# Adjacency converted evenly over a chunk into a bf16 scratch, diagonal chunks by needed columns, loops written out

**Trace summary.** The page is one execution under the profiler, slowest core; times in us unless marked ns, Lnnn a source line. Parts: engine busy times, 40 slices in busy tenths (PEclk is TensorE's granted clock), DMA queues, the critical chain, the costliest instruction groups (busy, mean ns, idle before and its releaser), DMA issues. The chain is left out here.

```text
span 2702.6 us, 67170 instructions
## 1 busy us (share of the span) xinstructions
PE 2450.8 (91%) x23425; PEld 1669.4 (62%) x23425; DVE 1788.6 (66%) x4586; ACT 1492.9 (55%) x2170; POOL 312.1 (12%) x364
## 2 busy tenths in 40 slices
PE   6990299989899999999969989999999999999999
PEld 3540298989898989899944434444444444444444
DVE  7888899989898989899955523333333444445553
ACT  3334678787878788888732224443444444444433
POOL 2213200000000000000000011111111212222331
PEclk9995699999999999999979999999999999999999
DMA  6113508172727262636211127666667778889996
GB/s 225 47 50 84 132 28 180 59 175 66 168 68 166 78 156 83 150 92 142 97 35 47 32 67 172 152 154 161 170 164 186 185 193 204 213 227 234 244 243 151
DMA packets 612752, 370.08 MB, mean 137 GB/s; under 512 B 416657, under 2 KB 539665, under 8 KB 610577
## 3 DMA queue, kind: packets, MB, share of 16 engines
q1 hardware_dynamic: 612624, 368.73, 53.8%
HBM read 213.39 MB, written 54.59 MB: 99 GB/s over the span
## 5 line engine op out<-in xcount | busy, mean ns | idle before, releaser
L789 PE MATMUL bank<-xs,mask 128*128 128x129 f16 (+1 forms) x16384 | 987.9, 221 | 168.1 <-DVE mask L915 167.9
L789 PEld LDWEIGHTS bank<-xs,mask 128*128 128x128 bf16 x16384 | 964.2, 98 | 191.8 <-DVE mask L915 144.4
L828 ACT ACTIVATE sign<-f2b,f 128x512 bf16<-128x512 f32 x1024 | 670.0, 713 | 151.6 <-DVE mask L915 144.1
L1441 PE MATMUL bank<-v,pT 128*128 128x512 f16 x3072 | 688.7, 379 | 0.4 <-DMA pT<-low_row 0.4
L915 DVE TENSOR_SCALAR mask<-sign,qm 128x512 bf16<-128x512 bf16 x2048 | 599.5, 346 | 48.4 <-issue 33.8
L1441 PEld LDWEIGHTS bank<-v,pT 128*128 128x128 f16 x3072 | 300.7, 98 | 342.4 <-DMA pT<-low_row 1.4
L1416 PE MATMUL bank<-hT 128*128 128x512 f16 x1728 | 402.0, 383 | 11.4 <-DVEq L1530 5.8
L905 DVE TENSOR_TENSOR sign<-sign,aT 128x1024 bf16<-128x1024 bf16 x512 | 349.8, 683 | 33.1 <-ACT sign L828 32.4
L1547 DVE CUSTOM_DVE_ANT_0 pr<-bank,neg 128x512 f32<-128x512 f32 x144 | 99.5, 691 | 403.7 <-PE bank L1416 336.8
L1481 ACT ACTIVATE e_row<-bank 128x512 f32<-128x512 f32 x112 | 66.9, 598 | 435.0 <-DVE cmax L1547 434.9
L1416 PEld LDWEIGHTS bank<-hT 128*128 (+1 forms) x1728 | 170.3, 99 | 217.0 <-issue 14.0
(11 more groups left out here) (136 smaller groups left out, 1495.8 us busy)
## 6 DMA issues: line engine op xcount, KB each, us to landing
stage<-in_adj_dram SPq DMA_DIRECT2D x128, 512.0 KB, 4.3
neg<-in_adj_dram SPq DMA_DIRECT2D x256, 256.0 KB, 3.4
e_scratch<-e_col SPq DMA_DIRECT2D x112, 256.0 KB, 2.7
x_in<-in_x_dram SPq DMA_DIRECT2D x8, 1024.0 KB, 7.6
y_scratch<-y_sb SPq DMA_DIRECT2D x32, 256.0 KB, 2.0
f2b<-f_scratch SPq DMA_DIRECT2D x32, 256.0 KB, 3.4
y<-y_scratch SPq DMA_DIRECT2D x8, 1024.0 KB, 5.7
x_scratch<-y SPq DMA_DIRECT2D x8, 1024.0 KB, 5.5
```

The source lines that it names most:

```text
L789: op = nc.tensor.matmul(slot(h % 2, i), mask[:, t4, br, it * P:(it + 1) * P], xs[:, h, bass.ds(q * 4 + t4, 1), br, pt, 0:XW].rearrange("p ...
L828: last = nc.scalar.activation(sign[:, q % 2 * 2 + u, j, :], f2b[:, h % 2, :], ACT.Sign, bias=k.f12[:, h, bass.ds(q * 4 + 2 * u + j, 1)])
L1441: last = nc.tensor.matmul(bank[6 + u][:], pT[:, g // 2, a, g % 2 * 4 + j, :], v[:, b, g * 4 + j, :], start=(g == 0 and j == 0 and a == b), ...
```

**Starting point.**

| what | before |
| --- | --- |
| median of 3 runs | 2703.12 us (2701.66 to 2703.98) |
| the profiled execution's own time | 2704.41 us |
| its span | 2702.6 us |
| PE (TensorE) busy | 2450.8 us, 91% |
| DVE (VectorE) busy | 1788.6 us, 66% |
| ACT (ScalarE) busy | 1492.9 us, 55% |
| POOL (GpSimd) busy | 312.1 us, 12% |
| DMA traffic | 370.08 MB, 137 GB/s on the mean |
| mean granted TensorE clock | 0.963 of full speed |

**Reference program.**

```python
def layer0(inputs, adjacency, ...):            # 4 heads of 128
    support = (inputs @ weight).reshape(N, H, D).transpose(1, 0, 2)
    logits = f1 + f2                           # [h, i, j], rank one before the leaky ReLU
    w = jnp.where(logits >= 0, logits, 0.2 * logits)
    mask = (w * adjacency) != 0
    attn = jax.nn.softmax(jnp.where(mask, w * adjacency, -1e30), axis=-1) * mask
    return einsum('hij,hjd->hid', attn, support) + bias + inputs @ proj_w + proj_b

def layer1(x, adj, ...):
    node_att = jax.nn.softmax(x @ node_w, axis=0)
    h = x @ edge_w
    e = jnp.where(adj > 0, h @ h.T, -9e15)     # symmetric before the mask
    return adj * (node_att * jax.nn.softmax(e, axis=1)) @ (x @ weight) + bias

x = layernorm(x + layer0(x, adj, ...))
x = layernorm(x + layer1(x, adj, ...))
```

**Modification.** The adjacency conversion writes a bf16 matrix to DRAM, adj_scratch. scale_support and attend0 store each converted pair there and turn 512 x 512 blocks ("quads", two pairs) from DRAM into aT. In attend0 the 16 conversions of the next chunk are placed 5, 2, 5 and 4 to heads 0 to 3, all before the chunk begins; all eight turns are issued in head 3. ScalarE's normalization of the chunk before comes at quad 7 of head 1 instead of quad 6. attend1 reads its masks from adj_scratch in bf16. Its diagonal chunk is computed only from the tile's own column on, and what lies left of that is read from the stored transposed logits, so the diagonal chunk's part right of the tile's own block is now transposed and stored too. The logit banks rotate over all computed chunks. The first half of the exponentials stays ahead of the saves and the second half comes after the first. The loops over chunks and over row tiles are written out; TensorE's loop over the quads of one head stays.

```diff
-    k.row_bf = over("row_bf", [P, 2, 2, IT, P], BF16, 2)
+    k.row_bf = over("row_bf", [P, 2, IT, 2 * P], BF16, 2)
...
+            def turn_quad(q):
+                for u in range(2):
+                    sp.wait_ge(bf_stored[u], q * 16 + 16)
+                sp.dma_start_transpose(k.aT[:, 4 * q:4 * q + 4, :], bf_dram[0:IC, q * IC:(q + 1) * IC]
+                                       ).then_inc(aT_in[q % 2], 16)
             for p in range(NT // 2):
                 sp.wait_ge(bf_done, p + 1)
-                sp.dma_start_transpose(k.aT[:, 2 * p:2 * p + 2, :].rearrange("q j (i n) -> q (j i) n", i=IT),
-                                       k.row_bf[:, p % 2, :, :, :].rearrange("q j i n -> q (j i n)")
-                                       ).then_inc(aT_in[p % 2], 16)
+                sp.dma_start(bf_r[:, 0, :, p * 256:p * 256 + 256], k.row_bf[:, p % 2, :, :]
+                             ).then_inc(bf_stored[p % 2], 16)
                 if p + 2 < NT // 2:
                     load_pair(p + 2)
+                if p >= 3 and p % 2:
+                    turn_quad(p // 2 - 1)
+            turn_quad(NT // 4 - 1)
...
+                    act.wait_ge(bf_stored[p % 2], p // 2 * 16)
+                nc.scalar.activation(k.row_bf[:, p % 2, :, :], k.stage[:, p % 2, :, :], ACT.Copy
+                                     ).then_inc(bf_done, 1)
             for t in range(NT):
                 high(t, t % 2)
             low(NT - 1, 1)
...
-    SIGN0, EDGE0, MASK0, FREE0, BF0, SUM0, Y0 = 17, 2, 7, 4, 2, 2, 1
-    EARLY = {1 + p * 7 // 4: p for p in range(NP) if 1 + p * 7 // 4 < NP}
-    LATE = {1 + p * 7 // 4 - NP: p for p in range(NP) if 1 + p * 7 // 4 >= NP}
+    SIGN0, EDGE0, MASK0, FREE0, SUM0, Y0 = 17, 2, 7, 4, 2, 1
+    PAIR_AT = ((1, 2, 4, 5, 7), (1, 3), (1, 2, 4, 5, 7), (0, 2, 4, 6))
+    PAIRS = [(h, q) for h in range(H) for q in PAIR_AT[h]]
+    assert len(PAIRS) == NP
...
-            def load_pair(c, p):
-                wait_apart(sp, s["bf_done"], (c - 1) * NP + p - 1 + BF0, passed[0])
-                sp.dma_start(stage[:, p % 2, :, :],
-                             adj_r[:, bass.ds(c, 1), :, p * 256:p * 256 + 256].rearrange("p c i n -> p (c i) n")
+            def load_pair(n):
+                c, p = n // NP + 1, n % NP
+                if n >= 2:
+                    sp.wait_ge(s["bf_done"], n - 1)
+                sp.dma_start(stage[:, p % 2, :, :], adj_r[:, c, :, p * 256:p * 256 + 256]
                              ).then_inc(stage_in[p % 2], 16)
-            def turn_pair(c, p):
-                wait_apart(sp, s["bf_done"], (c - 1) * NP + p + 1 + BF0, passed[0])
-                wait_apart(sp, s["edge_done"], ((c - 1) * H + H - 1) * NP + p + 1 + EDGE0, passed[0])
-                sp.dma_start_transpose(aT[:, 2 * p:2 * p + 2, :].rearrange("q j (i n) -> q (j i) n", i=IT),
-                                       row_bf[:, p % 2, :, :, :].rearrange("q j i n -> q (j i n)")
-                                       ).then_inc(aT_in[p % 2], 16)
-            def pairs(c, placed):
-                for p in placed.values():
-                    turn_pair(c, p)
-                    if p + 2 < NP:
-                        load_pair(c, p + 2)
+            def store_pair(c, p):
+                n = (c - 1) * NP + p
+                sp.wait_ge(s["bf_done"], n + 1)
+                sp.dma_start(bf_r[:, c, :, p * 256:p * 256 + 256], row_bf[:, p % 2, :, :]
+                             ).then_inc(bf_stored[p % 2], 16)
+                if n + 2 < (NIC - 1) * NP:
+                    load_pair(n + 2)
+            def turn_quad(c, q):
+                for u in range(2):
+                    sp.wait_ge(bf_stored[u], ((c - 1) * NQ + q) * 16 + 16)
+                sp.wait_ge(s["edge_done"], ((c - 1) * H + H - 1) * NP + q * 2 + 2 + EDGE0)
...
-            load_f2(0, 3)
-            next_adjacency(0)
-            with sp.Fori(1, NIC - 1) as c:
-                pairs(c, LATE)
-                load_f2(c, 2)
-                load_f2(c, 3)
-                store_y(c - 1)
-                load_y(c)
-                next_adjacency(c)
-            pairs(NIC - 1, LATE)
-            load_f2(NIC - 1, 2)
-            load_f2(NIC - 1, 3)
-            store_y(NIC - 2)
-            load_y(NIC - 1)
+            load_pair(0)
+            load_pair(1)
+            for c in range(NIC):
+                for h in range(H):
+                    if h == 2 and c:
+                        store_y(c - 1)
+                        load_y(c)
+                    for q in range(NQ):
+                        if c < NIC - 1 and (h, q) in PAIRS:
+                            store_pair(c + 1, PAIRS.index((h, q)))
+                        if c < NIC - 1 and h == H - 1 and q:
+                            turn_quad(c + 1, q - 1)
+                    if h < 2:
+                        load_f2(c, h + 2)
+                    elif c < NIC - 1:
+                        load_f2(c + 1, h - 2)
+                if c < NIC - 1:
+                    turn_quad(c + 1, NQ - 1)
...
             def to_bf(c, p):
-                act.wait_ge(stage_in[p % 2], ((c - 1) * (NP // 2) + p // 2) * 16 + 16)
-                if p >= 2:
-                    act.wait_ge(aT_in[p % 2], ((c - 1) * (NP // 2) + p // 2) * 16)
-                else:
-                    act.wait_ge(aT_in[p % 2], (c - 1) * (NP // 2) * 16)
-                nc.scalar.activation(row_bf[:, p % 2, :, :, :],
-                                     stage[:, p % 2, :, :].rearrange("q i (j n) -> q j i n", j=2),
-                                     ACT.Copy).then_inc(s["bf_done"], 1)
+                n = (c - 1) * NP + p
+                act.wait_ge(stage_in[p % 2], n // 2 * 16 + 16)
+                if n >= 2:
+                    act.wait_ge(bf_stored[p % 2], n // 2 * 16)
+                nc.scalar.activation(row_bf[:, p % 2, :, :], stage[:, p % 2, :, :], ACT.Copy
+                                     ).then_inc(s["bf_done"], 1)
...
+                if c < NIC - 1 and (h, q) in PAIRS:
+                    to_bf(c + 1, PAIRS.index((h, q)))
...
                         if h == 1 and prev is not None:
                             if q == 4:
                                 deviation(prev)
-                            if q == 6:
+                            if q == 7:
                                 normalize(prev)
...
             chunk(0, None)
-            with act.Fori(1, NIC - 1) as c:
+            for c in range(1, NIC - 1):
                 chunk(c, c - 1)
...
                 if h == 0:
-                    if at_least(c, 1):
-                        dve.wait_ge(aT_in[u], ((c - 1) * NQ + q) * 16 + 16)
+                    if c:
+                        dve.wait_ge(aT_in[q], c * 16)
...
             edges(0, 0, 0, 0)
             chunk(0, None)
-            with dve.Fori(1, NIC - 1) as c:
+            for c in range(1, NIC - 1):
                 chunk(c, c - 1)
...
+    def columns(t, i):
+        return slice(t % IT * P if i == 0 else 0, IC)
+    def turned_rows(t, i):
+        return slice(t % IT + 1 if i == 0 else 0, IT)
+    CHUNKS = [(t, i) for t in range(NT) for i in range(computed(t))]
+    CHUNK = {ti: n for n, ti in enumerate(CHUNKS)}
+    TURNS = [(t, i) for t, i in CHUNKS if i or t % IT < IT - 1]
+    TURN = {ti: n for n, ti in enumerate(TURNS)}
+    def masked_at(t, i):
+        n = computed(t)
         first = n + 2 * (i - max(n, 2))
...
+        found = [LEFT] if i == 2 and t % IT else []
+        return found + ([i] if i < n else [c for c in (first, first + 1) if n <= c < NC] if i >= 2 else [])
...
             def load_neg(n):
                 t, i = n // NC, n % NC
                 c = (t // IT + i) % NC
-                sp.dma_start(neg[:, i % 4, :], adj_r[:, t, c * IC:(c + 1) * IC]).then_inc(neg_in[i % 4], 16)
+                sp.dma_start(neg[:, i % 4, :], bf_r[:, t, c * IC:(c + 1) * IC]).then_inc(neg_in[i % 4], 16)
...
+            def load_e(t):
+                done = TURN[t - 1, 0 if t % IT else 1] + 1
+                sp.wait_ge(e_stored[0], 16 * ((done + 1) // 2))
+                if done > 1:
+                    sp.wait_ge(e_stored[1], 16 * (done // 2))
+                if t >= 2:
                     sp.wait_ge(s["lo"], (t - 1) * 4)
-                    sp.dma_start(pr[:, u, 0:R * IC], e_r[:, t, 0:R * IC]).then_inc(e_in[u], 16)
+                sp.dma_start(pr[:, t % 2, 0:t * P], e_r[:, t, 0:t * P]).then_inc(e_in[t % 2], 16)
+            def store_turned(t, i):
+                n, rows = TURN[t, i], turned_rows(t, i)
+                sp.wait_ge(s["eT_out"], n + 1)
+                sp.dma_start(eT_r[:, t // IT + i, rows, t * P:(t + 1) * P], e_col[:, n % 2, rows, :]
+                             ).then_inc(e_stored[n % 2], 16)
...
+            def logits(t, i):
+                g = CHUNK[t, i]
+                if g >= NB:
+                    pe.wait_ge(s["s_done"], PIECE[CHUNKS[g - NB]])
+                c, n, cols = t // IT + i, 0, columns(t, i)
                 for a, b in ((0, 0), (0, 1), (1, 0)):
```

(182 more changed lines are left out.)

139 lines of the change are left out of this document (41 added, 98 removed).

**Outcome.** The edit saved 2.9% of the run time.

The changed kernel takes 2624.34 us (median of four runs, 2624.06 to 2629.13) against 2702.5 us for the kernel before (four runs, 2701.66 to 2703.98): ratio 0.9714, 95% interval 0.9698 to 0.9731, or 78 us less.

A forecast was written before the change was run, and what follows sets the result against it. VectorE and TensorE were taken to pace the first attention, TensorE the second. From 2703 us, 63 and 27 less and 5 more for the support tail gave 2618, taken as 2625 us, range 2580 to 2685.

The forecast's parts named there:

- its largest term: First attention: 10 us less for each of six chunks and 3 for the last, 63 us less in all.
- the 7 us of reserve: Whole kernel: the sum of 2618 us was taken as 2625, as VectorE may give back less.
- three losses: First attention: ScalarE waits for adjacency loads (29.6 us) and variance chain (27.9), VectorE's issue waits at the chunk loop (33.8).
- the whole excess: First attention: chunks that convert for the next one take 133 us, chunk 0, which converts none, 117.
- VectorE stays too full for all 16 us: First attention: VectorE's load lets the edits remove only most of a converting chunk's excess, estimated at 10 us.
- the forecast 27 us less: Second attention: shortened diagonal-chunk matmuls save 34 us, 48 added transposes cost 7, net 27 us less.
- TensorE is the bound, nearly without idle: Second attention: TensorE sets the time, so the net 27 us of work taken off it comes off the kernel.
- Halved mask loads feed GpSimd, which isn't on the path: Second attention: smaller mask loads serve only GpSimd, off the path, so no gain was counted for them.
- The tail of the support stage: End of support stage: a store and a DRAM read before each transpose lengthen it by an estimated 5 us.
- The feared turn to slower: First attention, head 3: quads from DRAM take 10 us or more, VectorE waits over 20 us per chunk, about 2760 us; slower 0.09.

**Why the prediction came out right, and where two of its steps did not.**

The forecast was 2625 us in a range of 2580 to 2685; the kernel took 2624.34 us, 78 us less. It lies in the range because its largest term was right. That it is within 1 us is luck: the second attention gave 12 us less than forecast, and the first attention's 3 us more, the support stage's 3 us less and the 7 us of reserve covered that.

**The main cause: the first attention's chunks run at 122.0 us instead of 132.1, 66 us of the 80 us that the profiled span lost.** The forecast was 10 us for each of six chunks and 3 for the last, 63 us. TensorE's idle time there fell from 58.1 to 8.5 us, and its matmuls, the same in number, were busy 16.3 us less at a higher granted clock. The forecast named three losses, and runs that undid or made one edit alone show each of them to be real:

- Conversions spread over four heads, the largest seen from the old kernel. With everything else of the change kept and the 16 conversions crowded into heads 2 and 3, the kernel took 2666.88 us, 43 more than the changed one, and ScalarE waited 69.5 us for adjacency loads instead of 3.8. From the other side: the old kernel with all its loops over chunks of that attention written out and the normalization moved gained 28.8 us there, which leaves 37 us for all that the change does to the conversions. The crowded places are not the old ones (heads 3 and 0), and the path through DRAM and the earlier loads were not tried alone, so how the 37 us split is open.
- VectorE's loop over chunks written out. Alone in the old kernel it gave 25 us; put back alone into the changed one it cost 39. The prediction counted VectorE's own 33.8 us of issue waits; at the boundary looked at TensorE stood 6.2 us and then ran at a granted clock of 0.83, with 148 matmuls per 10 us instead of 177. The Trainium skill ("Runtime: NRT & Kernel Launch", section "Instruction fetch mechanics") says that a taken branch whose target isn't in the instruction window waits until that code is fetched; by that rule straight-line code has no such stall, and the traces agree (10 issue waits, 33.8 us, before; none once written out). That the waits are fetches is the page's account; no row of a trace names them.
- The normalization one quad later. Alone it gave 15 us: ScalarE's wait in front of it, 4.0 us in each of seven chunks, fell from 27.9 to 2.3 us in all, and VectorE's for signs from 32.4 to 20.8.

These losses overlap: loop and normalization gave 23.4 and 11.6 us of the stage alone and 28.8 together with the other loops, and the loop's removal in the old kernel raised VectorE's wait for signs from 32.4 to 52.8 us. The prediction left room for less than the whole excess ("VectorE stays too full for all 16 us"), and VectorE is now busy for 119.3 of 121 us.

**Second attention: the forecast 27 us less was too much.** The profiled stage went from 1112.8 to 1097.8 us, 15 less, and the mean over several profiled kernels gives 10 less. The work taken off TensorE was sized well: the shortened diagonal matmuls were forecast at 34 us and measured 33.5, the added transposes cost 9.9 instead of 7, and TensorE's busy time in the stage fell by 24.7 us. The step that failed is "TensorE is the bound, nearly without idle", carried over to the kernel after: its idle time rose from 19.5 to 29.2 us. Of that, 4.1 us are waits of the last rows for turned probabilities (0.4 before, 4.5 after). The late rows' other waits went from 5.6 us, for VectorE, to 9.0, nearly all for ScalarE's saves, and those of the first rows from 7.5 to 9.8. In the longest late one, 4.7 us, the save of the diagonal chunk comes in ScalarE's order behind a high part that waited 6.39 us for a transfer, a table load and an exponential. That the shorter matmul work of a row tile no longer covers this delay is the reading that fits; no run tried the save in another place.

**"Halved mask loads feed GpSimd, which isn't on the path" was wrong in what it made of the masks, nothing.** With the whole new second attention but fp32 masks the kernel took 2700.36 us against 2702.77 (ratio 0.9983 to 1.0002), so the diagonal saving by itself is nearly all given back. TensorE was idle 34.8 us in the stage then, against 29.2 to 29.9 with bf16 masks. By which way the masks act is open. The DMA engines were 0.97 and 0.95 busy over late rows, against 0.85 and 0.88 with bf16 masks, so other transfers may have been held up; and VectorE waited 56.1 us for GpSimd's masks against 41.3, so the masks themselves may have come late. Full DMA engines alone do not do it, since the kernel before has 0.98 there with TensorE busy for 98.4 of 100 us. bf16 masks alone in the old kernel were not tried, so how much they give without the shorter diagonal is open too.

**The tail of the support stage** grew by 1.8 us, not 5, an estimate that no row stood behind: the first matmul of the first attention starts at 322.0 instead of 320.2 us.

**The feared turn to slower did not come.** It needed transposes of 10 us and more from DRAM, which VectorE would wait for; a 512 x 512 block lands in 5.7 us on the median, 8.0 at most, and no wait for one is listed.

Sum as measured: -66.0 + 1.8 - 0.7 - 15.0 = -79.9 us of span, where the forecast sum was -63 - 27 + 5 = -85; the 7 us of reserve added to it (2618 to 2625) hid the miss.

**What to carry to other kernels.**

Where an engine works in order, side work such as conversions should be spread out, each piece placed where its data has long been asked for; the same 16 conversions crowded together cost 43 us here. Measure a suspected loss from both sides, added to the old kernel and undone in the new one: the two can differ (25 and 39 us for one loop here), since each depends on what else is being waited for. And when work is taken off the engine that bounds a stage, look at what stood just behind it: 33.5 us of matmuls, less 9.9 of added transposes, bought 10 to 15 us, and about 2 without the bf16 masks.

**What the runs showed that was not expected.**

- The end of a loop body on VectorE can cost more than the time VectorE stands. Put back into the changed kernel, the loop brought 21.9 us of issue waits and cost the stage 38.4 us: TensorE stood 26.7 us over five boundaries and ran at a granted clock of 0.69 to 0.85 over 10 us behind each. In the old kernel 33.8 us of issue waits cost only 23.4, as part of them came back as waits for signs.
- Writing out ScalarE's loop removed 11 of its table loads: in the first attention the kernel before has 12 of 1283 ns (6 before signs, 6 before square roots), the changed one has 1, and VectorE's loop alone written out leaves all 12. The Trainium skill ("ScalarE activation tables: per-element evaluation and per-set limits", section "Table sets in the compiler and the runtime") says that the compiler's back end places the loads per block. The counts fit that if each pass through the loop body counts as a block of its own (2 loads in each of 6 passes); which blocks it formed no trace shows. No gain can be told for it: with all loops out and the normalization moved, the stage gained 28.8 us, less than the 35.0 that VectorE's loop and the normalization gave singly.
- The same second attention took between 1104.6 and 1112.8 us in four kernels that differ only ahead of it, so one pair of profiles can't settle 5 us in this stage.
